# Queues and places in a step: residual loads, tables, casts and rotations of a two-layer transformer block

## The diff under test

The loads of XO move from SyncE's queue to GpSimd's, seven of a step's eight ahead of the loads of XBF and the last one behind them. The casts of the second layer's W1 (DRAM to DRAM) start one step earlier, but behind the step's last chunk of the first product. The rotary tables are loaded in ScalarE's queue. The first two loads of XF in a step are issued at slots 8 and 14 in place of slot 2. The rotations move one slot earlier. In the core, ScalarE computes the inverse deviations of the last normalization two tiles later than before, and VectorE defers one residual add and its statistics past a scaling of the attention's output.

```diff
@@ pool_program
-        if 1 <= g <= 6:
-            for d in range((g - 1) * 2, min(DCH, g * 2)):
+        if 0 <= g <= 6:
+
+            e.wait_ge(s("w1m"), HCH * (g + 1))
+        if 0 <= g <= 5:
+            for d in range(g * 2, min(DCH, g * 2 + 2)):
                 pool_w1(k, e, 1, d)
...
+        if g >= NW:
+            for j in range(7):
+                pool_xo(k, e, 8 * (g - NW) + j)
         if g + 2 < NATT:
 
             e.wait_ge(s("wo"), 4 * (g + 2))
             e.wait_ge(s("xs3"), 48 * (g + 2))
             pool_xbf(k, e, g + 2)
+        if g >= NW:
+            pool_xo(k, e, 8 * (g - NW) + 7)
...
+def pool_xo(k, e, m):
+
+    s = k.s
+    n, half = divmod(m, 2)
+    if m >= 2:
+        e.wait_ge(s("xoa"), m - 1)
+    e.dma_start(out=k.XO[:, half * 512:(half + 1) * 512],
+                in_=k.scr_x0[n * 128:(n + 1) * 128, half * 512:(half + 1) * 512]
+                ).then_inc(s("xol%d" % half), 16)
...
@@ sp_block_out
     else:
-        m = 2 * (n - 32)
-        sp_xo(k, e, m + 2)
-        sp_xo(k, e, m + 3)
         e.wait_ge(s("fin"), n - 31)
@@ sp_step
     for c in range(HCH):
-        if att and a > 0 and c == 0:
-            sp_tables(k, e, a)
-        if ffn and c == 2:
-            sp_xf(k, e, 4 * f)
-            sp_xf(k, e, 4 * f + 1)
-        if f == NW and c == 3:
-            sp_xo(k, e, 0)
-            sp_xo(k, e, 1)
+        if ffn and c in (8, 14):
+            sp_xf(k, e, 4 * f + (c - 8) // 6)
         if ffn and c % 2 == 1:
             sp_w1(k, e, f * DCH + c // 2 + 2)
@@ act_slot
+    if c == 0 and a > 0:
+        load_tables(k, e, a)
@@ act_core
+    late = [fill_at(i) for p, i in order]
+
     for pos, (p, i) in enumerate(order):
...
-        last_norms(fill_at(i))
-    last_norms(3)
+
+        if pos >= 2:
+            last_norms(late[pos - 2])
+    last_norms(late[-2] + late[-1] + 3)
     sums(3)
@@ dve_slot
-    if 8 <= c <= 11:
-        rotate(c - 8)
-    if 16 <= c <= 19:
-        rotate(c - 12)
+    if 7 <= c <= 10:
+        rotate(c - 7)
+    if 15 <= c <= 18:
+        rotate(c - 11)
@@ dve_core
     gather(3)
-    outs(12)
+    ended = fill.done(12)
+    for grp in ended:
+        dve_out(k, e, f, grp)
     over_sums(3)
+    for grp in ended:
+        dve_last(k, e, f, grp)
     outs(11)
```

More of the change, by code:

```diff
@@ L527, in sp_program @@
         if t == 24:
-            sp_tables(k, e, 0)
+            load_tables(k, e, 0)
         e.wait_ge(s("gap"), t + 1)
@@ L578, in sp_w1, with load_tables @@
                         ).then_inc(s("w1l%d" % sl), 16)
-def sp_tables(k, e, a):
+def load_tables(k, e, a):
     s = k.s
@@ L602, in sp_xf @@
                 ).then_inc(s("xfl%d" % (n % 2)), 16)
[L605 to L615, removed]
 def sp_block_out(k, e, f, sb):
```

## The program it belongs to

```python
def _layer(x, wqkv, qs, ksc, wo, lg, lb, w1, b1, w2, b2):
    h = shift_token(x)                      # second half of the columns from the token before
    q, k, v = to_heads(split(h @ wqkv, 3))  # 8 heads of 64
    q, k = l2norm(q) * qs, l2norm(k) * ksc
    q, k = rotary_xpos(q, k)
    o = local_attention(q, k, v)            # windows of 512, own and previous, causal
    x = x + o @ wo
    h = shift_token(x)
    h = (h - mu) / sqrt(var + 1e-05) * lg + lb
    a, g = split(h @ w1, 2)                 # 1024 -> 2 x 2730
    x = x + (a * gelu(g)) @ w2 + b2
    return x

x = layernorm(x + attention(x))             # one head of 64, causal over 4096 tokens
y = x
for l in range(2):
    y = _layer(y, ...)
out = layernorm(x + y)
```

## The kernel as it stood

| what | value |
|---|---|
| median of 3 runs | 3233.16 us (3229.44 to 3573.88) |
| the profiled execution | 3227.91 us, span 3226.3 us |
| spans of the eight cores | 3183.2 to 3226.3 us |
| TensorE matmuls busy | 2872.0 us (89% of the span) |
| VectorE, ScalarE, GpSimd busy | 1669.9, 1305.3, 224.0 us |
| chain that ended last | TensorE 60%, VectorE 14%, issue 9%, DMA 8%, ScalarE 6% |
| W1X loads (1 MB) | x160, 5.3 us from issue to landing (median) |

### Profiler output for the unedited kernel

How to read it: one execution, slowest core, us unless ns; L and a number is a source line. 1 busy time by engine, 2 the same in 40 slices (tenths; PEclk the granted TensorE clock), 3 DMA queues, 4 the chain that set the end, 5 groups by cost and what they waited for, 6 DMA issues and landing times.

```text
span 3226.3 us, 47317 instructions; the slowest of 8 cores (3183.2 to 3226.3 us)
## 1 busy us (share of the span) xinstructions
PE 2872.0 (89%) x14797; PEld 1302.2 (40%) x15088; DVE 1669.9 (52%) x2959; ACT 1305.3 (40%) x1942; POOL 224.0 (7%) x257
## 2 busy tenths in 40 slices
PE   5767579999999999999899898989989898989998
PEld 3322234444444444444344343434344343434443
DVE  4676635454554536354445356464545555464543
ACT  3545434344343534353534244343524334343521
POOL 6341100000000000000000100000000000000000
PEclk8898689999999999999999999999999999999999
DMA  6699743746555554636563754334353534335353
GB/s 145 161 158 159 152 124 120 169 128 153 136 141 136 144 137 137 141 128 157 139 164 127 189 151 120 126 111 163 110 167 117 158 115 125 132 113 163 114 170 107
DMA packets 240545, 452.28 MB, mean 140 GB/s; under 512 B 75526, under 2 KB 125062, under 8 KB 240304
## 3 DMA queue, kind: packets, MB, share of 16 engines
q1 hardware_dynamic: 157392, 371.91, 35.1%
q0 software_dynamic: 70608, 59.75, 15.3%
q10 hardware_dynamic: 12304, 17.58, 1.9%
HBM read 408.00 MB, written 106.27 MB: 159 GB/s over the span
## 4 chain that ended last, share of the span: by engine, by line
PE 60%; DVE 14%; issue 9%; DMA 8%; ACT 6%; ACTq 1%; DVEq 1%; SPq 1%; POOL 0%; POOLq 0%
PE ps L718 14%; PE ps L717 13%; PE ps L741 11%; PE ps L760 9%; DMA sb_W1X<-scr_w 4%; DMA sb_XO<-scr_x 3%; PE ps L859 3%; PE ps L896 3%; ACT sb_AEX L1192 2%; PE ps L872 2%; DVE sb_MXT L1661 1%; DVE sb_T L1387 1%; DVE sb_RAW L1381 1%; DVE sb_U L1331 1%; DVE sb_OU L1513 1%
## 5 line engine op out<-in xcount | busy, mean ns | idle before, releaser
L718 PE MATMUL ps<-sb_H,sb_W1X 128*128 128x512 bf16 x2688 | 1031.2, 384 | 28.6 <-DVE sb_U L1331 18.5
L717 PE MATMUL ps<-sb_H,sb_W1X 128*128 128x512 bf16 x2532 | 971.0, 384 | 36.4 <-DMA sb_W1X<-scr_w 33.2
L741 PE MATMUL ps<-sb_W2R,sb_U 128*128 128x512 bf16 (+1 forms) x2709 | 682.7, 381 | 10.4 <-issue 6.8
L1331 DVE SCALAR_TENSOR_TENSOR sb_U<-ps,sb_CP,sb_GEL 128x512 bf16<-128x512 f32 x352 | 261.8, 748 | 813.9 <-ACT sb_GEL L1090 813.7
L1090 ACT ACTIVATE sb_GEL<-ps,sb_CP 128x512 f32<-128x512 f32 x352 | 241.0, 687 | 809.5 <-PE ps L718 795.0
L717 PEld LDWEIGHTS ps<-sb_H,sb_W1X 128*128 128x128 bf16 x2688 | 265.6, 99 | 375.7 <-issue 82.1
L718 PEld LDWEIGHTS ps<-sb_H,sb_W1X 128*128 128x128 bf16 x2688 | 265.6, 99 | 308.2 <-issue 13.6
L741 PEld LDWEIGHTS ps<-sb_W2R,sb_U 128*128 128x128 bf16 (+1 forms) x2816 | 243.7, 98 | 358.9 <-issue 137.8
L760 PE MATMUL ps<-sb_QKVW,sb_HT 128*128 128x512 bf16 x1533 | 362.6, 380 | 6.5 <-ACT sb_HT L1117 6.1
L1192 ACT ACTIVATE sb_AEX<-ps 128x1024 bf16<-128x1024 f32 (+3 forms) x312 | 299.3, 987 | 86.7 <-PE ps L872 85.9
L1546 DVE TENSOR_TENSOR sb_AEX<-sb_AEX,sb_MASK 128x256 bf16<-128x256 bf16 (+1 forms) x312 | 112.3, 363 | 280.6 <-ACT sb_AEX L1192 278.8
(11 more groups left out here) (131 smaller groups left out, 2771.6 us busy)
## 6 DMA issues: line engine op xcount, KB each, us to landing
sb_W1X<-scr_w SPq DMA_DIRECT2D x160, 1024.0 KB, 5.3
sb_XR<-scr_x SPq DMA_DIRECT2D x64, 512.0 KB, 7.7
scr_a<-sb_XR SPq DMA_DIRECT2D x64, 512.0 KB, 5.1
sb_XF<-scr_a SPq DMA_DIRECT2D x64, 512.0 KB, 7.7
scr_w<-w POOLq DMA_DIRECT2D x40, 512.0 KB, 33.9
sb_XG<-x SPq DMA_DIRECT2D x32, 512.0 KB, 10.2
scr_x<-sb_XG SPq DMA_DIRECT2D x32, 512.0 KB, 9.7
sb_XBF<-scr_x POOLq DMA_DIRECT2D x64, 256.0 KB, 9.1
```

What stands on the lines that cost most here:

```text
L717: e.matmul(k.ps(b), k.W1X[:, w0:w0 + 128], rhs, start=(dc == 0), stop=(dc == DC - 1))
L718: i = e.matmul(k.ps(b + 1), k.W1X[:, w0 + 2048:w0 + 2176], rhs, start=(dc == 0), stop=(dc == DC - 1))
L741: i = e.matmul(k.ps(4 + half), k.U[0:rows, c * 512 + sb * 128: c * 512 + (sb + 1) * 128], k.W2R[0:rows, c * DM + half * 512: c * DM + (hal ...
L1331: e.scalar_tensor_tensor(out=k.U[0:wd, c * 512:(c + 1) * 512], in0=k.ps(2 * (c % 2), 512, wd), scalar=k.cp("b1a%d_%d" % (f // NW, c), wd), ...
```

## On the chip

The kernel now needs 3.7% less time.

The kernel after takes 3111.6 us (median of 4 runs, 3107.55 to 3243.53), the kernel before 3231.56 us in the same comparison: ratio 0.9627, 95% interval 0.9605 to 0.9649, which is 120.5 us less. The profiled execution took 3107.55 us, span 3106.0 us.

The account below looks back on a forecast made before the run. The prediction took TensorE to bound the kernel, with only waits removable: 25 (casts) + 27 (residual block) + 15 (square roots, adds) + 15 (rotations) = 82 us less, so 3150 us, with 3112 to 3190 holding it 8 times in 10.

Parts of the forecast that it names:

- The step that failed: Both layers: TensorE's work in a step, 167 us busy, stays the same, so only waits can be removed.
- the square roots and adds: Second layer: later square roots and adds give back 15 of the 34.6 and 18.3 us waited on AEX and OT.
- The casts: First layer: casts moved behind the phase's last product give back 25 of 33.2 us TensorE waits for weight blocks.
- The residual block: Second layer, step's end: early residual loads end TensorE's wait for XF and halve that for U, giving 27 us.
- The rotations: Waits on QK: rotations one slot earlier take perhaps half of the 36.6 us, 15 us.
- The way in which nothing would be gained: Both layers: residual loads hold back bf16 blocks, rotations delay U; 5 us new waiting per step, time stays 3220 us.

## Looking back

### Why the prediction was right in direction and too small

The main cause of the 120 us is that TensorE stopped waiting in the second layer, where 77.6 us went out of six steps, and there by two things of equal weight: the residual blocks' early loads (with them put back in SyncE's queue the six steps took 28.3 us more) and the later places of the last normalization's square roots, adds and statistics (put back, 28.2 us more). The first layer gave 34.7 us; with the weight casts, and the QKVW loads behind the same gate, put back, its steps took 23.9 us more.

**The step that failed.** The forecast held that TensorE's work in a step is fixed at 167 us and that only waits can be removed, and it added up 82 us of waits. Of the 120 us, 26.2 were no wait but busy time, the same matmuls at a higher granted clock. The other 94 are 12 more than the 82, and there the mis-sized term is that of the square roots and adds: 15 us of the waits on AEX and OT were forecast to go, and 28.2 went.

**The casts: right in size, in part by luck.** The forecast gave 25 us for taking the casts from the start of a step, where they slow the third weight block; the casts put back cost 23.6 us. The wait that it named is real: in each of five ordinary steps of the first layer the kernel before waited once for W1X, 15 us into the step and 16.4 us in all. But the 33.2 us that it took for the first layer were those of the whole kernel; 23.0 lie in that layer, and 9.6 in the first step of the second. And the 23.6 us are mostly another thing: 16.9 lie in one step, in which the new wait on the last chunk of the first product also delays the loads of QKVW, and which the kernel before ran in 7.5 us less than the kernel with the casts put back. In the ordinary steps the casts share the wait with the tables and the first loads of XF: with the casts alone at their old place 5.5 us of waits came back, with the tables and XF loads alone none, and a kernel with all of them at their old places waited 15.8. So in these steps the parts put back one by one understate what they gave together.

**The residual block: the mechanism right, the size between what its two runs gave.** The forecast read that the 128x512 block takes 14.05 us to land and that VectorE stands in order behind it. SyncE's timeline of the kernel before shows why it is late:

```profile
2173.20 3.04 SPq L669 DMA_DIRECT2D scr_a<-sb_XR  x4
2176.64 1.93 SPq L613 DMA_DIRECT2D sb_XO<-scr_x  x2
```

and VectorE's what it costs:

```profile
2177.49 0.68 DVE L1468 TENSOR_TENSOR sb_XF<-sb_XF,sb_XO 128x512 f32<-128x512 f32 x1
...
2190.78 0.69 DVE L1468 TENSOR_TENSOR sb_XF<-sb_XF,sb_XO 128x512 f32<-128x512 f32 x1 [8.09 <-DMA sb_XO<-scr_x]
```

The two halves are issued behind four stores of 512 KB, the first of them 7.5 us after VectorE had done with that half of XO (at 2169.1). GpSimd's timeline of the kernel after, at the same place of a step:

```profile
2109.27 0.54 POOL L513 DMA_DIRECT2D sb_XO<-scr_x  x1 [11.51 <-DVE sb_XF L1471]
2110.59 2.13 POOL L528 DMA_DIRECT2D sb_XBF<-scr_x  x4 [0.78 <-DMA sb_XSH<-sb_XR]
2118.32 0.55 POOL L513 DMA_DIRECT2D sb_XO<-scr_x  x1 [5.60 <-DVE sb_XF L1471]
```

Each half is issued as soon as VectorE has read it, and VectorE no longer waits for XO. The blocks also land sooner. The profile of the two issues at 2176.64 and 2178.25 before, then of those at 2109.27 and 2118.32 after:

```profile
DMA to landing us min/median/max: 13.1/13.6/14.1
```

```profile
DMA to landing us min/median/max: 4.8/4.8/4.8
```

```profile
DMA to landing us min/median/max: 7.9/7.9/7.9
```

The median over all 64 loads (3.6 us before, 4.1 after) hides these: in each of the six steps the first half of the step's last block took 13.6 to 15.7 us before and 4.3 to 4.9 after. In SyncE's queue the last of the four stores landed at 2190.07 and the two halves at 2190.69 and 2191.32, behind it; in GpSimd's the half that was issued at 2118.32, after all four stores, landed at 2126.25, before the first of them (2126.41). The Trainium skill (DMA: Bandwidth & Descriptors, Issuing engines are not separate DMA queues) says that transfers started by SyncE, ScalarE or GpSimd run on the same 16 DMA engines; the trace agrees: with SyncE's stores and GpSimd's loads both under way before, the busy share of those engines is 1.07 and 1.04 from 2175 to 2185, so the move bought no further engines. What it changed is the moment of issue, and the place behind 2 MB of stores in one queue. No run separates the two, and by the times either would nearly do: VectorE was ready for the half at 2182.7; issued at 2176.64 and with 4.8 us to land it would have been there at 2181.5, issued at 2169.1 and with 14.05 us at 2183.2 (estimates from these rows).

The forecast gave this 27 us, from the recorded waits on XF and U. With the loads put back the kernel took 34.6 us more, 28.3 of them in the six steps, where 18.0 were waits on XF and U; moved alone they gave 48.6 us, 40.2 of them in the six steps. In waits on XF and U alone it was 18.0 and 23.2 us, less than the 27; what the term lacked is the clock.

**The term that was missing: the clock.** The sum counted idle time and took 167 us of busy time in a step as fixed. It wasn't: a step of the second layer before was at a granted clock of 0.97, one after at 1.00, and TensorE's busy time fell by 26.2 us in all, 18.4 of them in the six steps. Behind a wait of 3.14 us it fell to 0.50 of full speed and stayed there, through 32 transposes and a second wait of 3.18 us, until 2204 us, right behind the 14.05 us that the forecast quoted. With the XO loads alone put back, 8.3 us of busy time came back with 18.0 us of waits on XF and U.

**The square roots and adds: under half of their size.** The forecast gave 15 us of the 34.6 and 18.3 us on AEX and OT. They fell by 20.3 and 7.9 us, and putting the places back cost 28.2 us in the six steps (44.3 in all, with a wide interval and 22 us of another origin in one of its two executions): 19.1 us of waits, and the rest with the lower clock. The discount was a guess; the trace had the number for it. In the first layer, which has no such square roots, eight steps had 6.3 us of waits on AEX, and those six of the second layer 23.3, so that 23.3 - 6.3 * 6 / 8 = 18.6 us of these were the roots' alone. ScalarE's timeline before shows one of them, an instruction of 0.2 us that stopped the exponentials for 4.48 us, upon which TensorE waited 1.99 and 1.34 us for AEX:

```profile
2135.04 0.20 ACT L1106 ACTIVATE sb_FRS<-sb_FMV 128x1 f32<-128x1 f32 x1 [4.48 <-DVE sb_FMV L1479]
```

**The rotations: right, as far as can be told.** Forecast 15 us; with them put back the kernel took 13.9 us more, which the intervals don't tell from nothing, and by the waits it is 13.6, because 6.3 and 2.6 of the 22.5 us on QK moved to U and AEX.

**The way in which nothing would be gained: no sign of it.** XBF, held behind seven residual loads in GpSimd's queue, never makes TensorE wait in the second layer: at the place shown GpSimd had been idle for 0.78 us before its loads, until XSH had landed, so the residual loads ahead of them held nothing back there. The rotations' way in front of U cost 6 us in all, not 5 us in each step.

What stays open is the way in which the parts interact. The XO move is worth 14 us more as the first part than as the last, casts and tables cost more together than one by one, and with the disturbed execution left out the undone parts leave 20 us of the 120.5 that no single part gives. The 9.6 us of waits for W1X in the second layer's first step fell to 2.3, and no run shows by which part. Which of ScalarE's square roots and VectorE's deferred add did how much wasn't separated by a run; by the waits it is 17.6 us on AEX against 6.7 on OT.

### What to carry to other kernels

A load that is needed in a hurry should not stand in a queue behind large stores. Here that cost twice: SyncE issued the load 7.5 us after its buffer was free, and it then took 14 us to land where 4.8 were enough in another queue. Look at the transfer that is waited for and not at the median of its kind. A tiny instruction that waits for another engine, in the middle of a stream that feeds the bottleneck, holds up that stream for its whole wait; put it where its input has long been there. A part put back alone can cost more than it had won, or less: compare each step with the kernel before too. When waits of the bottleneck are removed, look at its granted clock beside them: busy time can shrink too, here by 26 us on top of the waits.

### What the runs showed of the hardware

- Two waits of TensorE of about 3 us, with 32 transposes between them, came with a granted clock of 0.50 and 0.54 in two windows of 5 us; the transposes between the waits were slow already, and the matmuls behind the second ran at half rate for 4.7 us although they then stood back to back; a single wait of 4.74 us for W1X was followed by a stretch of 128x512 matmuls of 0.63 us instead of 0.38, for about 3 us. Shorter waits did it too: with the square roots put back, four waits of 1.85 to 1.98 us for AEX were each followed by 7 us at 0.50.
- What a load stands behind depends on its queue: with the loads of XO in SyncE's queue 256 KB landed 0.6 us after the last of four 512 KB stores issued ahead of it; in GpSimd's queue such a load landed before all four, though issued after them.
- One step with hardly any waits (187.72 us busy of 189.30) ran at a granted clock of 0.87 (0.81 for 140 us, then 1.00) on two cores of one die, in the run with the square roots put back; the other six cores had 1.00 there, and the same step took 167 to 168 us in the other kernels. No run here shows why.
- A cast of 512 KB of weights, DRAM to DRAM, took 33.9 us from issue to landing in the median of 40 before, and 24.9 us in the kernel after, where half of them start behind the first product instead of beside it.
